# Attention stack of four layers on one core: scratch reads in pieces, loads placed earlier, three float32r products for the full-attention scores, remainders on VectorE, layer 2 projected in other beats

## The edit

- Stacks: `k_scratch` is laid out anew. The stacks are read in four pieces (`k0`, `q0`, `k1`, `q1`: half of the pairs of heads for k, one half of the tokens for q), each with its own semaphore, and the first tile of each round waits only for the pieces that it needs. In the plan a read stands four beats after the projection instead of two.
- Loads: image 2 is loaded 12 beats before its use, the later images 5 beats, instead of 3; the use of image 2 moves from slot 16 to 24.
- Full scores: q and k of layers 2 and 3 are kept as two float32r parts, and a score block is the sum of three products (upper x upper, upper x lower, lower x upper), in PSUM. The scale goes into the weights once.
- Remainders: ScalarE writes the upper part only; VectorE computes the lower part from the PSUM bank (item `rest`) for all four layers. Before, ScalarE also copied the whole, and GpSimd subtracted. `place_remainders` places the item.
- Projections and output chunks of full beats take the banks of the score tiles (`narrow`). The projection of layer 2 (images 2 to 6) moves from head beats into the full phase; `up` and the norm of layer 3 move too. `FULL_BEAT_WEIGHT` goes from 1.6 to 1.1.
- Buffers: `v_heads` is packed to 17 columns a head (products read 32 columns as before), `whole` goes, and `o_turn`, `o_inv`, `oT`, `shift_parts` have one buffer instead of two, with waits for it.

```diff
-TAKEN_BY_ACT = ("in", "up", "back", "q", "k", "v")
+TAKEN_BY_ACT = ("in", "up", "back", "v")
+HALVES = PROJECTIONS + ("out0", "out1")
...
+        self.narrow = {c for b, (kind, _) in enumerate(self.beats) if kind == "full"
+                       for c in self.extra.get(b, []) if c[0] == "chunk" and c[1] in HALVES}
...
+    def place_remainders(self):
+        for n in reversed(range(len(self.order))):
+            item = self.order[n]
+            if item[0] != "chunk" or item[1] not in SPLIT:
+                continue
+            at, pairs, works = n + 1, 0, 0
+            while at < len(self.order) and self.order[at][0] not in ("tile", "write", "values", "rest"):
+                pairs += self.in_pairs(self.order[at])
+                works += self.in_work(self.order[at])
+                if pairs == 2 or works == WORK_BANKS:
+                    break
+                at += 1
+            else:
+                at += at < len(self.order) and self.order[at][0] == "tile"
+            self.order.insert(at, ("rest", *item[1:]))
...
-                if c % 2:
-                    self.put(at[n] + 2, ("read", g, n[0]))
+                for piece in {"k1": ("k0",), "q0": ("q0",), "q1": ("k1", "q1")}.get(n, ()):
+                    self.put(at[n] + 4, ("read", g, piece))
...
-                at = h(g0 - 2, {2: 16, 3: 23, 4: 18}.get(i, 14))
-                put(at - 3, ("load", i))
+                at = h(g0 - 2, {2: 24, 3: 23, 4: 18}.get(i, 14))
+                put(at - (12 if i == 2 else 5), ("load", i))
...
-                self.chain(f(k2 - 1, 1), 2, i, ln_fast)
-                self.project(h(2 * i + 3, 1), 2, i, one)
+                end = self.chain(f(k2 - 1, 1), 2, i, ln_fast)
+                self.project(end, 2, i, ["k0+k1", "q0+q1", "v0+v1"])
...
-                at = h(2 * i + 6, 1 if 2 * i + 6 == 14 else 13)
+                at = h(6, 13) if i == 0 else h(2 * i + 5, 1)
...
-    FULL_BEAT_WEIGHT = 1.6
+    FULL_BEAT_WEIGHT = 1.1
...
+                if n == "q0":
+                    order += [("read", i, "k0"), ("read", i, "q0")]
+                elif n == "q1":
+                    order += [("read", i, "k1"), ("read", i, "q1")]
...
-                            nc.scalar.activation(whole[:, n % 2, :], bank, ACT.Identity, bias=bias, scale=scale)
-                            to = parts[:, n % PARTS_RING, 0, :]
...
+                        nc.scalar.activation(parts_of(name, layer, i)[0], bank, ACT.Identity,
+                                             bias=bias_of(name, layer)).then_inc(upper_ready, 1)
...
+                def rest(name, layer, i):
+                    upper, to = parts_of(name, layer, i)
+                    dve.wait_ge(upper_ready, plan.upper[name, layer, i] + 1)
+                    nc.vector.scalar_tensor_tensor(to, bank_of(("chunk", name, layer, i)), bias_of(name, layer),
+                                                   upper.bitcast(F32), ALU.add, ALU.subtract
+                                                   ).then_inc(taken_by["dve"], 1)
...
-                    if n == 0 and r % ROUNDS_OF_STAGE == 0:
-                        for name in "kq":
-                            pe.wait_ge(stacked[name], 32 * (r // ROUNDS_OF_STAGE + 1))
+                    if n == 0:
+                        for piece in (("k0", "q0"), ("q1",), ("k1",), ())[r % ROUNDS_OF_STAGE]:
+                            pe.wait_ge(stacked[piece], 32 * (r // ROUNDS_OF_STAGE + 1))
...
-                    for half in range(2):
-                        last = nc.tensor.matmul(pairs[:, plan.half["scores", n], half, :], q_full[:, k % 2, P * t:P * (t + 1)],
-                                                k_full[:, k % 2, columns_of(half)], start=True, stop=True)
+                    products = list(zip(Q_PART, K_PART))
+                    for q, key in products:
+                        for half in range(2):
+                            last = nc.tensor.matmul(pairs[:, plan.half["scores", n], half, :],
+                                                    q_full[:, k % 2, q, queries], k_full[:, k % 2, key, columns_of(half)],
+                                                    start=(q, key) == products[0], stop=(q, key) == products[-1])
```

More of the change, by code:

```diff
@@ L96, in __init__, with in_pairs, in_work @@
         self.order += self.full_values(2 * m + 1) + [("y", m)]
+        self.place_remainders()
         self.count()
+    def in_pairs(self, item):
+        return (item[0] in ("pair", "scores", "turn") or
+                item[0] == "chunk" and item[1] not in NO_BANK + SMALL and item not in self.narrow)
+    def in_work(self, item):
+        return (item[0] in ("tile", "shift") or item[0] == "chunk" and item[1] not in NO_BANK and
+                not self.in_pairs(item))
+    def place_remainders(self):
[13 more added lines that the diff above has]
+            self.order.insert(at, ("rest", *item[1:]))
     def put(self, beat, *items):
@@ L299, in beat @@
             order = []
-            for step in self.PATTERNS[min(4, len(groups))]:
+            chunk = any(c[0] == "chunk" and c[1] not in NO_BANK for c in extra)
+            for step in (self.CHUNK_PATTERNS if chunk else self.PATTERNS)[min(4, len(groups))]:
                 if step == "P" and pairs:
@@ L354, in count @@
         ring = 0
-        self.turn_nth, self.half, self.rows_first = {}, {}, {}
+        self.half, self.rows_first, self.upper = {}, {}, {}
         for item in self.order:
@@ L362, in count @@
                 self.rows_first[item] = 1 - rows
-            if kind == "turn":
-                self.turn_nth[item] = len(self.turn_nth)
-            if kind in ("tile", "shift") or kind == "chunk" and item[1] in SMALL:
+            if self.in_work(item):
                 bank = n % WORK_BANKS
@@ L369, in count @@
                 held[bank] = item
-            elif kind in ("pair", "scores", "turn") or kind == "chunk" and item[1] not in NO_BANK:
+            elif self.in_pairs(item):
                 self.half[item] = ring % 2
@@ L376, in count @@
                 self.use[item] = len(self.use)
-                self.takes[item] = sum(self.taker(c) == self.taker(item) for c in self.takes)
+            if kind == "chunk" and item[1] in SPLIT:
+                self.upper[item[1:]] = len(self.upper)
+            elif kind in ("shift", "rest") or kind == "chunk" and item[1] not in NO_BANK:
+                taken = ("chunk", *item[1:]) if kind == "rest" else item
+                self.takes[taken] = sum(self.taker(c) == self.taker(item) for c in self.takes)
             if kind == "chunk" and item[1] == "stats":
@@ L600, in full_stage, with parts_of, bias_of @@
             return (n // KT, *FULL_STAGES[n // KT])
+        def parts_of(name, layer, i):
+            if layer < LAYERS_WITH_HEADS:
+                both = parts[:, (4 * plan.head_index[layer, i] + SPLIT.index(name)) % PARTS_RING, :, :]
+            else:
+                to = q_full if name[0] == "q" else k_full
+                both = to[:, plan.full_index[layer, i] % 2, :, columns_of(half_of(name))]
+            return both[:, 0, :], both[:, 1, :]
+        def bias_of(name, layer):
+            return qbias[:, layer:layer + 1] if name[0] == "q" else vec_of(layer, 3)
         def y_done(layer, i, pairs_of_tiles):
@@ L642, in read @@
                     for c in range(4 * g + first, 4 * g + first + 2):
-                        sp.wait_ge(parts_out[c % PARTS_RING], 48 * (c // PARTS_RING + 1))
+                        if n == "k" or c % 2 == at:
+                            sp.wait_ge(parts_out[c % PARTS_RING], 48 * (c // PARTS_RING + 1))
+                    some = slice(HEAD_PAIRS // 2 * at, HEAD_PAIRS // 2 * (at + 1))
                     for half in range(2):
-                        rows = to[ROWS * half:ROWS * half + STACK, g % 2, :, :, :].rearrange("r a m t -> r (a m) t")
-                        heads = scratch[n].rearrange("b r a (m h) t -> h (b r) (a m) t", h=2)
-                        sp.dma_start(rows.bitcast(F32), heads[half]).then_inc(stacked[n], 16)
+                        part = slice(ROWS * half, ROWS * half + STACK)
+                        if n == "k":
+                            rows = ks[part, g % 2, :, some, :].rearrange("r a m t -> r m (a t)")
+                            heads = k_scratch.rearrange("b r (m h) a t -> h (b r) m (a t)", h=2)[half, :, some, :]
+                        else:
+                            rows = qs[part, g % 2, at, :, :]
+                            heads = q_scratch.rearrange("b r a (m h) t -> h a (b r) m t", h=2)[half, at]
+                        sp.dma_start(rows.bitcast(F32), heads).then_inc(stacked[piece], 16)
                 def shift(r):
@@ L787, in chunk @@
                     elif kind == "v" and layer < LAYERS_WITH_HEADS:
-                        to = v_heads[:, plan.head_index[layer, i] % 2, tiles_of(half), :, 0:HD]
+                        to = v_heads[:, plan.head_index[layer, i] % 2, tiles_of(half), 0:HEADS * (HD + 1)]
```

(12 more changed lines are left out.)

105 lines of the change are left out of this document (51 added, 54 removed).

## What the kernel has to compute

```python
# layers 0 and 1: 8 heads of 16 channels, group norm
q, k, v = split(norm(x) @ w_qkv + b)
p = softmax(q k^T / sqrt(16)); o = p v            # per image and head, 1024 x 1024
x = (x or norm(x)) + o @ w_out + b_out            # layer 0 adds x, layer 1 adds norm(x)
# layers 2 and 3: one head of 128 channels; layer norm (2) or group norm (3)
q, k, v = norm(x) @ Wq + bq, norm(x) @ Wk + bk, norm(x) @ Wv + bv
p = softmax(q k^T / sqrt(128)); o = p v
x = x + o @ Wp + bp
```

## Where the time went without the edit

| | before |
|---|---|
| median of 3 runs | 2514.67 us |
| profiled execution: its time, its span | 2518.1 us, 2516.3 us |
| PE busy | 2308.1 us (92%) |
| DVE busy | 1718.7 us (68%) |
| ACT busy | 1519.8 us (60%) |
| POOL busy | 199.6 us (8%) |
| chain that ended last: PE, DVE, ACT, DMA | 71%, 15%, 5%, 4% |
| granted TensorE clock, mean | 0.964 of full speed |
| first score tile (L1138) starts at | 69.19 us |
| PE weight loads of score tiles held by DVE maxima, 140 to 600 us | 190.0 us, 268 times |
| ACT copies of q and k of the head layers, L803 and L807 | 128 of about 0.69 us |
| DVE 128x512 operation on two sources (L936) | 0.75 us |

### Profiler output for the unedited kernel

The page is one execution under the profiler, slowest core; times in us unless marked ns, Lnnn a source line. Parts: engine busy times, 40 slices in busy tenths (PEclk is TensorE's granted clock), DMA queues, the critical chain, the costliest instruction groups (busy, mean ns, idle before and its releaser), DMA issues.

```text
span 2516.3 us, 33719 instructions
## 1 busy us (share of the span) xinstructions
PE 2308.1 (92%) x13042; PEld 1117.5 (44%) x13042; DVE 1718.7 (68%) x3219; ACT 1519.8 (60%) x1785; POOL 199.6 (8%) x182
## 2 busy tenths in 40 slices
PE   3879799999999999999999999999999997999999
PEld 2323233333443346433464335533365333644777
DVE  3779589788778767676777776776667854762332
ACT  1356566666567764687547774487645884476554
POOL 3000010100010101010010100001000010000000
PEclk7699899999999999999999999999999998999999
DMA  4220431404040404004040311304031031000000
GB/s 128 58 57 20 91 76 27 101 12 100 1 101 10 101 1 101 18 27 76 16 90 14 74 29 44 67 10 101 1 77 34 2 74 28 6 5 1 5 5 18
DMA packets 60334, 113.72 MB, mean 45 GB/s; under 512 B 5264, under 2 KB 8080, under 8 KB 60048
## 3 DMA queue, kind: packets, MB, share of 16 engines
q1 hardware_dynamic: 60176, 111.58, 20.2%
HBM read 55.98 MB, written 54.53 MB: 44 GB/s over the span
## 4 chain that ended last, share of the span: by engine, by line
PE 71%; DVE 15%; ACT 5%; DMA 4%; issue 3%; SPq 1%; POOL 0%; ACTq 0%; DVEq 0%; POOLq 0%
PE work L1138 16%; PE outs L1189 15%; DVE part_max L950 10%; PE pairs L1202 9%; PE outs L1223 9%; PE pairs L1166 7%; PE pairs L1115 5%; PE pairs L1066 5%; ACT probs L835 3%; PE pairs L1111 2%; DMA q_stack<-shift_parts 1%; DVE stats L880 1%; DVE neg_max L975 1%; PE pairs L1120 1%; DMA k_scratch<-parts 1%
## 5 line engine op out<-in xcount | busy, mean ns | idle before, releaser
L950 DVE TENSOR_REDUCE part_max<-work 128x1 f32<-128x512 f32 x2048 | 1300.0, 681 | 470.9 <-PE work L1138 468.4
L835 ACT ACTIVATE probs<-pairs 128x1024 f32<-128x1024 f32 x1024 | 1016.1, 1023 | 423.8 <-PE pairs L1166 409.7
L1138 PE MATMUL work<-k_stack,q_stack 62*128 62x512 f32 x2048 | 773.9, 475 | 64.9 <-DVE part_max L950 36.3
L1166 PE MATMUL pairs<-q_stack,k_stack 64*128 64x512 f32 x2048 | 611.8, 449 | 37.8 <-DMA q_stack<-shift_parts 26.7
L1138 PEld LDWEIGHTS work<-k_stack,q_stack 62*128 62x128 f32 x2048 | 321.6, 190 | 692.8 <-DVE part_max L950 566.3
L1189 PE MATMUL outs<-probs,v_heads 128*32 128x512 f32 x4096 | 561.4, 621 | 0.0
L842 ACT ACTIVATE probs<-pairs,neg_max 128x1024 f32<-128x1024 f32 x128 | 142.8, 1115 | 324.1 <-DVE neg_max L975 324.1
L1166 PEld LDWEIGHTS pairs<-q_stack,k_stack 64*128 64x128 f32 x2048 | 266.7, 189 | 107.1 <-ACT probs L835 61.0
L975 DVE TENSOR_REDUCE neg_max<-pairs 128x1 f32<-128x1024 f32 x128 | 156.6, 1223 | 184.0 <-PE pairs L1202 183.3
L1223 PEld LDWEIGHTS outs<-v_full,probs 128*128 128x128 f32 x2048 | 247.0, 192 | 70.3 <-issue 66.6
L1223 PE MATMUL outs<-v_full,probs 128*128 128x128 f32 x2048 | 252.9, 276 | 9.5 <-issue 9.5
(11 more groups left out here) (90 smaller groups left out, 908.4 us busy)
## 6 DMA issues: line engine op xcount, KB each, us to landing
k_scratch<-parts SPq DMA_DIRECT2D x96, 256.0 KB
k_stack<-k_scratch SPq DMA_DIRECT2D x32, 768.0 KB, 10.5
q_scratch<-parts SPq DMA_DIRECT2D x96, 256.0 KB
q_stack<-q_scratch SPq DMA_DIRECT2D x32, 768.0 KB, 10.2
q_stack<-shift_parts SPq DMA_DIRECT2D x256, 4.0 KB
tmp<-x SPq DMA_DIRECT2D x7, 512.0 KB, 3.5
out<-y SPq DMA_DIRECT2D x14, 256.0 KB, 2.0
w<-weights SPq DMA_DIRECT2D x1, 1152.0 KB, 6.5
```

The source lines that it names most:

```text
L835: nc.scalar.activation(probs[:, plan.prob[u], 2 * n:2 * n + 2, :], pairs[:, plan.half["pair", t], :, :], ACT.Exp, scale=HEAD_SCALE).then_i ...
L950: nc.vector.tensor_reduce(part_max[:, r % 2, column:column + 1], bank_of(("tile", r, n)), AX_X, ALU.max, negate=True).then_inc(tile_max, 1)
L1138: nc.tensor.matmul(bank_of(("tile", r, n)), qs[rows, i, a, heads, P * t:P * (t + 1)], ks[rows, i, keys, heads, :], start=True, stop=True). ...
L1166: last = nc.tensor.matmul(pairs[:, plan.half["pair", t], half, :], ks[rows, i, key // QT, first + n, P * (key % QT):P * (key % QT + 1)], q ...
```

## A guess before measuring

TensorE, busy 92% of the span, was taken to bound the kernel. The terms -55 - 12 - 12 - 10 + 15 + 7 = -67 us gave 2448 us, 8 times in 10 between 2410 and 2485.

## On the chip

The edit saved 3.6% of the run time.

| | before | after |
|---|---|---|
| median of 4 runs | 2515.25 us (2514.51 to 2517.45) | 2427.3 us (2425.24 to 2429.35) |
| profiled execution, its span | 2516.3 us | 2425.1 us |

The ratio is 0.9637, 95% interval 0.9616 to 0.9657: 88 us faster by the medians. The forecast was 2448 us, -67 us.

The account below looks back on a forecast made before the run.

Parts of the forecast that it names:

- The scores: Full-attention scores: six float32r instructions take 1.3 us against 1.71 us for four float32 ones; over 128 tiles, -55 us.
- The weight of full beats: Weight 1.1 moves about 18 tiles per pair of stages to head beats, where ScalarE and VectorE near their limit: +5 to +10 us.
- Later projections of layer 2 only move: Projections of layer 2 placed later: work only moves, with no term of its own in the sum.
- The start: First score tile, at 69.2 us: half-size reads and waits by piece let it begin some 12 us earlier, -12 us.
- The load of image 2: Load holding TensorE 12.6 us: asked for twelve beats ahead of use instead of three, it holds nothing, -12 us.
- The shift rows: TensorE's 26.7 us behind the shift rows: earlier releases of the queue take perhaps half, -10 us.
- The remainders: 128 remainders go to VectorE at about 0.75 us each; some 28 fall between 140 and 600 us: +15 us.
- The rival: Full scores: float32r on all 128 rows takes two passes, 0.43 us; +110 us, about 2600 us; slower overall had 0.06.

## Review

### Why the direction and the order of size were right, and which steps were not

The forecast was -67 us; the kernel became 88 us faster (2515.25 to 2427.3 us). By the two traces the full beats of layers 2 and 3 became 49 us shorter, the time up to the end of head stage 4 became 34 us shorter, the later head stages 8 us.

No single step makes the 88 us, and the main cause is not the one that the forecast put first. The largest price that a run shows is that of the arrangement of the full phases: with the weight of full beats, the places of layers 2 and 3, and the banks of the projections and output chunks put back together, the changed kernel took 2467.96 us, 42 us more (ratio to the old kernel 0.9804 instead of 0.9637). With the full scores as one float32 product again it took 2454.32 us, 27 us more; with the reads of the stacks two beats behind their projections instead of four, 2446.1 us, 16 us more. The first score tile starts 13.7 us earlier, of which 4 are the waits by piece. Against it, 23 us go to the remainders on VectorE. These are prices of undoing one thing in the finished kernel, each good to about 8 us; they overlap and need not add up to 88. The 42 us also hold waits that only the remainders on VectorE bring, so the old kernel's share of them is not known.

**The scores, forecast -55 us: right in mechanism, too large.** It was said that a float32r product of 512 columns takes one pass of 0.21 us also on all 128 rows, so that six are cheaper than four float32 passes. The trace has 0.21 us. But a tile gives back 0.31 us and not 0.4, as the next weight load now shows with 0.23 us, after 0.07 us before; over 128 tiles this makes 40 us. With one float32 product put back the kernel took 27 us more. Only the last 40 beats, which hold no score tiles of the head layers, gave the full 0.31 us each (201.0 against 188.3 us). In a phase of 16 beats with such tiles 2.7 of 5.0 us arrived (97.8 against 95.1 us): 0.7 us were lost to more standing still, and 1.5 us to the granted clock, which is at half for 3.4 us of the changed kernel's phase and for none of the other's. Where the changed kernel's phase ran at full clock throughout, in the run whose first tile of a stage waits for all pieces, it took 93.6 us. The forecast had no term for the clock.

**The weight of full beats, forecast +5 to +10 us: wrong sign, the step that failed most.** It was said that tiles moved to head beats come to where ScalarE and VectorE are near their limit. The price of the place that they leave was never asked. With 1.6 put back alone the kernel took 2454.26 us, 30 us more. 17 tiles fewer shorten a phase of 16 full beats by 5.7 us and lengthen the two head stages behind it by 2.4 us: 0.34 us a tile in a full beat, 0.14 in a head beat (0.03 to 0.19 over the four phases), with the same busy time of TensorE in both kernels. Of TensorE's own work a tile takes 0.19 us in either place; in a full beat it adds 0.14 us of standing still, in a head beat it takes 0.05 us of it away.

**The banks of the chunks: left out of the sum.** The forecast did not price that projections and output chunks of full beats take the score tiles' three banks instead of the two double banks. With the double banks put back alone the kernel took 2464.29 us, 40 us more, at the same busy time of TensorE in a phase (89.4 us, while the phase lasts 99.1 instead of 95.1). A bank that ScalarE empties and VectorE then reads again, in its turn behind a tile's maximum, is held longer; in one of two double banks that stops the next full scores, 18 times and by up to 1.4 us; in a phase of 16 beats TensorE stands still 9.7 us that way, 5.7 us with the tile banks. How much of the 40 us the old kernel paid, in which ScalarE alone emptied that bank, was not measured. Weight and banks cost 30 and 40 us singly and 42 us together with the moved projections, so they cover each other. The Trainium skill, page "TensorEngine Tiling (Array Packing)", section "PSUM Bottleneck", says of tiling that it speeds up TensorE and not the emptying of PSUM, which may then become the bottleneck. The speed comes from the scores here and not from tiling, but the runs agree in kind: with weight, places and banks as before, the phases are back at 98.7 to 100.4 us (101.0 in the old kernel) in spite of the faster scores.

**"Later projections of layer 2 only move": as forecast.** With the projection of layer 2 and the upward step of layer 3 put back alone the kernel took 2416.41 us, 7 us less, which the intervals do not part from nothing.

**The start, forecast -12 us: right.** The first tile came 13.7 us earlier (55.5 for 69.2 us). The reason given, smaller reads and waits by piece, was only partly right: with a wait for all pieces at the start of each stage the first tile came at 59.5 us, so 4 us are the waits by piece. The other 9.7 us come from the rest of the change, by inference from the order of the transfers and the shorter chain ahead of them; no run parted these.

**The load of image 2, forecast -12 us by asking earlier: the stall went, for another reason.** With the loads three beats ahead again, and the use of image 2 at its old slot, the load held TensorE 3.1 us instead of 12.6, and the kernel took 2431.38 us, 2 us more, which is nothing that can be told. That the rest comes from the queue being free is inferred from what was left, not tried by itself.

**The shift rows, forecast -10 us: too small.** TensorE waited 26.7 us for them before, 3.6 us after. With the reads two beats after the projection instead of four TensorE waited 10.0 us for them in stage 0 alone, and the kernel took 16 us more: the queue stood at the read until the writes had landed, and the shift rows behind it went out at 118.3 instead of 108.9 us.

**The remainders, forecast +15 us in the first 600 us: near in size, wrong in place.** It was said that some 28 of the 128 fall where VectorE holds TensorE up, between 140 and 600 us. With 117 of the 128 cut from 512 to 32 columns the kernel took 2404.6 us, 23 us less; of the 15.8 us that the profiled execution shows by the last exponential, 4.9 lie in head stages 0 to 4. In the changed kernel 20 remainders fall between 140 and 600 us.

The rival, that a float32r product on all 128 rows takes two passes of 0.43 us, fell: six of them passed in 1.26 us.

### What to carry to other kernels

When work can stand in one of two kinds of place, price it in both from the trace: here a score tile cost 0.34 us in one and 0.14 us in the other, and moving 17 per phase was worth about as much (30 us) as the faster scores (27 us). When an instruction that reads a PSUM bank a second time is added, ask who waits for that bank, and put such banks in the ring with the most room: here this was worth 40 us. In a queue that works in order, a transfer that must wait for another's landing delays everything behind it; placing it two beats later was worth 16 us, without a byte less moved.

### What the runs showed of the hardware

Six float32r products of 512 columns, each with a weight load of its own, followed one another every 0.21 us on all 128 rows, while a float32 product of the same shape took two instructions of 0.43 us; three float32r products with split operands thus took 0.63 us against 0.86. The float32 weight load of 128 columns behind them showed with 0.23 us, where behind a float32 product 0.07 us of it showed.
The granted clock rose too: 0.977 of full speed over the span instead of 0.964. In the old kernel it stood at the lower of its two levels (half) for 181 us, in the new one for 109 us; 41 of the 72 us of difference lie in head stages 0 to 4, whose windows have 0.97 instead of 0.94. There TensorE's busy time fell by 6.0 us (507.5 to 501.5) with nearly the same count of instructions, and its standing still by 15 us. What part of this the clock has, no run parted. In a full phase of the changed kernel's work, 3.4 us at the lower level cost 1.5 us (95.1 against 93.6 us).
